# A fused attention and ternary FFN block in fp32: x joins the first tile on VectorE, and w2 is centred ahead of the down products

## What was changed

Four things. The first tile's residual x is no longer added by a product with the identity into PSUM, but by VectorE into a new tile x1_first, which the steps behind it read. w2_centred = w2_scaled - (its gain row) / 512 is formed by VectorE and used for the down products; the copy gain_row, the step neg_mean and the step subtract_mean are gone. x1_first and w2_centred are new SBUF tiles. Calls are put in a new order on all four engines. The diff, from which the declarations of tiles and semaphores are cut:

```diff
@@ -304,8 +304,8 @@
             k_low(0)
             k_low(1)
             k_low(2)
+            k_low(3)
             normalise(0)
-            k_low(3)
             normalise(1)
             v_low(1)
             normalise(2)
@@ -318,11 +318,11 @@
             normalise(9)
             normalise(10)
             normalise(11)
+            w2_scale(0)
             normalise(12)
             normalise(13)
             normalise(14)
             normalise(15)
-            w2_scale(0)
             ln2_power(0)
             w2_scale(1)
             w2_halve()
@@ -399,51 +399,51 @@
             w_high(2, 1)
             v_high(0)
             exponential(0, 0)
-            exponential(0, 1)
             w_high(3, 0)
             w_high(3, 1)
-            v_high(1)
+            exponential(0, 1)
             exponential(1, 0)
             exponential(1, 1)
-            probsT_copy(0)
             weight_sum(0)
+            v_high(1)
             exponential(2, 0)
-            probsT_copy(1)
             exponential(2, 1)
             weight_sum(1)
             exponential(3, 0)
+            probsT_copy(0)
+            probsT_copy(1)
             exponential(3, 1)
             exponential(4, 0)
             exponential(4, 1)
             exponential(5, 0)
             exponential(5, 1)
             exponential(6, 0)
+            exponential(6, 1)
+            exponential(7, 0)
             probsT_copy(2)
             probsT_copy(3)
-            exponential(6, 1)
-            exponential(7, 0)
             exponential(7, 1)
             exponential(8, 0)
             exponential(8, 1)
             exponential(9, 0)
             exponential(9, 1)
-            probsT_copy(5)
             probsT_copy(4)
             exponential(10, 0)
+            probsT_copy(5)
             exponential(10, 1)
             exponential(11, 0)
             probsT_copy(6)
+            probsT_copy(7)
             exponential(11, 1)
             exponential(12, 0)
             exponential(12, 1)
-            probsT_copy(7)
             exponential(13, 0)
             exponential(13, 1)
             exponential(14, 0)
             probsT_copy(8)
             exponential(14, 1)
+            probsT_copy(9)
             exponential(15, 0)
-            probsT_copy(9)
             exponential(15, 1)
             probsT_copy(10)
             probsT_copy(11)
@@ -573,13 +573,23 @@
             def w2_rows():
 
                 dve.wait_ge(w2_summed, 1)
-                nc.vector.tensor_copy(gain_row[:], ps_w2[:, 0:E])
                 nc.vector.tensor_tensor(bias_row[:], ps_w2[:, E:2 * E], b2_row, ALU.add).then_inc(rows_ready, 1)
 
+            def w2_centre():
+
+                dve.wait_ge(w2_gained, 2)
+                dve.wait_ge(w2_summed, 1)
+                nc.vector.scalar_tensor_tensor(out=w2_centred[:], in0=ps_w2[:, 0:E].unsqueeze(1).to_broadcast([P, HC, E]),
+                                               scalar=-1.0 / HID, in1=w2_scaled[:, 0], op0=ALU.mult,
+                                               op1=ALU.add).then_inc(w2_centred_ready, 1)
+
             def ln2(f):
 
                 dve.wait_ge(x1_made, PAIRS * (f + 1))
-                nc.vector.bn_stats(stats2[:, f], ps_x1[f]).then_inc(ln2_step, 1)
+                if f == 0:
+                    nc.vector.tensor_tensor(x1_first[:], ps_x1[0], x_sb[:, 1], ALU.add).then_inc(x_added, 1)
+                    dve.wait_ge(x_added, 1)
+                nc.vector.bn_stats(stats2[:, f], x1_of[f]).then_inc(ln2_step, 1)
 
             def ln2_end(f):
                 dve.wait_ge(ln2_step, 2 * f + 1)
@@ -590,7 +600,7 @@
 
             def norm_h(f):
                 dve.wait_ge(r2_ready, f + 1)
-                nc.vector.tensor_scalar(hn[:, f], ps_x1[f], mv2[:, f, 0:1], r2[:, f:f + 1],
+                nc.vector.tensor_scalar(hn[:, f], x1_of[f], mv2[:, f, 0:1], r2[:, f:f + 1],
                                         ALU.subtract, ALU.mult).then_inc(h_normed, 1)
 
             def affine_h(f):
@@ -601,7 +611,7 @@
 
             def residual(f):
                 dve.wait_ge(rows_ready, 1)
-                nc.vector.tensor_tensor(x_bias[:, f], ps_x1[f], bias_row[:], ALU.add).then_inc(x_bias_ready, 1)
+                nc.vector.tensor_tensor(x_bias[:, f], x1_of[f], bias_row[:], ALU.add).then_inc(x_bias_ready, 1)
 
             def ln3(f):
 
@@ -612,27 +622,18 @@
                 nc.vector.tensor_tensor_reduce(out=diagonal[:, f], in0=ps_gram[f][:, 0:P], in1=ident[:], scale=float(HID),
                                                scalar=sum_sq[:, f:f + 1], op0=ALU.mult, op1=ALU.add,
                                                accum_out=var3[:, f:f + 1]).then_inc(var3_ready, 1)
-                nc.vector.tensor_scalar(neg_mean[:, f:f + 1], ps_gram[f][:, P + 1:P + 2], 1.0 / HID, None,
-                                        ALU.mult).then_inc(mean_ready, 1)
-
-            def subtract_mean(f):
-
-                dve.wait_ge(mean_ready, f + 1)
-                dve.wait_ge(down_made, HC * (f + 1))
-                nc.vector.scalar_tensor_tensor(out=centred[:, f], in0=gain_row[:], scalar=neg_mean[:, f:f + 1],
-                                               in1=ps_down[f], op0=ALU.mult, op1=ALU.add).then_inc(centred_ready, 1)
 
             def output(f):
                 dve.wait_ge(r3_ready, f + 1)
                 dve.wait_ge(x_bias_ready, f + 1)
-                dve.wait_ge(centred_ready, f + 1)
-                nc.vector.scalar_tensor_tensor(out=y[:, f], in0=centred[:, f], scalar=r3[:, f:f + 1],
+                dve.wait_ge(down_made, HC * (f + 1))
+                nc.vector.scalar_tensor_tensor(out=y[:, f], in0=ps_down[f], scalar=r3[:, f:f + 1],
                                                in1=x_bias[:, f], op0=ALU.mult, op1=ALU.add).then_inc(y_ready, 1)
 
+            xT_high(0)
             q_low(0)
-            xT_high(0)
+            xT_low(0)
             xT_high(1)
-            xT_low(0)
             xT_low(1)
             q_low(1)
             k_first()
@@ -642,73 +643,72 @@
             mask_and_max(0)
             qk_copy(2)
             qk_copy(3)
+            q_low(3)
+            mask_and_max(1)
             invert(0)
-            mask_and_max(1)
-            q_low(3)
             v_copy(0)
+            v_copy(1)
             invert(1)
-            v_copy(1)
             mask_and_max(2)
             qk_copy(4)
             qk_copy(5)
             mask_and_max(3)
+            qk_copy(6)
             invert(2)
-            qk_copy(6)
             qk_copy(7)
             mask_and_max(4)
             invert(3)
             mask_and_max(5)
+            mask_and_max(6)
             invert(4)
-            mask_and_max(6)
+            invert(5)
             mask_and_max(7)
-            invert(5)
+            invert(6)
             v_copy(3)
+            v_copy(2)
             mask_and_max(8)
-            v_copy(2)
+            invert(7)
             mask_and_max(9)
-            invert(6)
-            invert(7)
-            weight_means()
             invert(8)
             mask_and_max(10)
+            weight_means()
             mask_and_max(11)
+            weight_gains()
+            weight_scales()
             invert(9)
-            weight_scales()
+            out_copies(0, 4)
+            invert(10)
+            ternary_minus(1)
             mask_and_max(12)
-            out_copies(0, 4)
+            ternary_plus(1)
+            invert(11)
             mask_and_max(13)
-            invert(10)
-            invert(11)
             mask_and_max(14)
-            ternary_minus(0)
+            out_copies(4, 4)
             invert(12)
-            ternary_minus(1)
             mask_and_max(15)
             invert(13)
-            out_copies(4, 4)
+            invert(14)
+            ln2(0)
+            invert(15)
+            ln2_end(0)
+            out_copies(8, 4)
+            ternary_minus(0)
             ternary_plus(0)
-            weight_gains()
-            invert(14)
-            invert(15)
-            ternary_plus(1)
-            out_copies(8, 4)
-            ln2(0)
-            ln2_end(0)
             norm_h(0)
             out_copies(12, 4)
             affine_h(0)
             ln2(1)
             ln2_end(1)
             norm_h(1)
+            affine_h(1)
+            w2_centre()
             w2_rows()
-            affine_h(1)
+            ln3(0)
             residual(0)
-            ln3(0)
+            ln3(1)
             residual(1)
-            subtract_mean(0)
             output(0)
-            ln3(1)
-            subtract_mean(1)
             output(1)
 
         @block.tensor
@@ -787,23 +787,21 @@
                                                 start=kt == 0, stop=kt == k // P - 1)
                 last.then_inc(out_made, 1)
 
-            def add_x(f):
-
-                t = QT - 1 - f
-                if f == 0:
-                    pe.wait_ge(inv_scale_ready, 1)
-                else:
-                    pe.wait_ge(scores_masked, 2 * (PAIRS + 4))
```

(59 more changed lines are left out.)

## The program it belongs to

```python
x = x + attention(layernorm(x), w_qkv, w_out)        # 16 heads of 64, causal
h = layernorm(x, ln1_g, ln1_b)
h = gelu(h @ ternary(w1).T + b1)                     # 128 -> 512, exact gelu
h = layernorm(h, ln2_g, ln2_b)                       # over the 512 hidden features
x = x + h @ ternary(w2).T + b2                       # 512 -> 128
# ternary(w): scale = 1 / clip(mean(|w|), 1e-5); clip(round(w * scale), -1, 1) / scale
```

## The kernel as it stood

| | us |
|---|---|
| median of 3 runs (51.52 to 51.61) | 51.6 |
| the profiled execution | 51.56 |
| its span, slowest core (core 7) | 49.5 |
| spans of the 8 cores | 48.7 to 49.5 |
| PE busy | 43.7 |
| DVE busy | 35.5 |
| ACT busy | 30.7 |
| POOL busy | 26.5 |

### One profiled run, no edit

One profiled execution on the slowest core, in us unless ns is written; L12 is line 12 of the kernel. 1 busy time (PEld: TensorE's weight loads), 2 busy tenths in 40 slices (PEclk: granted clock), 3 DMA queues, 4 the chain that ended last, 5 costly groups with the idle time before them and its releaser, 6 DMA issues.

```text
span 49.5 us, 1216 instructions; the slowest of 8 cores (48.7 to 49.5 us)
## 1 busy us (share of the span) xinstructions
PE 43.7 (88%) x384; PEld 38.1 (77%) x384; DVE 35.5 (72%) x148; ACT 30.7 (62%) x101; POOL 26.5 (53%) x42
## 2 busy tenths in 40 slices
PE   0899999596999999999999999999999999999500
PEld 0899894284858998687999898989888896999300
DVE  0053967379999999999497997988984744856620
ACT  3600550727994979799999999999089107171000
POOL 4705330140499956297807987660999994040400
PEclk9999999999999999999999999999999999999998
DMA  0494799999300000000000000000000000000101
GB/s 0 112 205 98 163 293 316 285 336 337 136 2 0 0 0 13 7 0 7 0 0 0 0 13 0 0 0 0 0 0 0 13 0 0 0 0 0 53 1 52
DMA packets 1573, 3.02 MB, mean 61 GB/s; under 512 B 160, under 2 KB 1056, under 8 KB 1568
## 3 DMA queue, kind: packets, MB, share of 16 engines
q1 hardware_dynamic: 1568, 2.96, 20.6%
HBM read 2.83 MB, written 0.13 MB: 60 GB/s over the span
## 4 chain that ended last, share of the span: by engine, by line
PE 69%; DMA 14%; DVE 4%; SPq 3%; issue 3%; ACT 3%; DVEq 0%
DMA w_sb<-w_qkv 14%; PE bank L770 12%; PE bank L785 12%; PE bank L759 10%; PE bank L806 8%; PE bank L836 4%; PE bank L846 4%; PE bank L830 4%; PE bank L745 3%; PE bank L736 2%; PE bank L737 2%; PE bank L738 2%; PE bank L746 2%; PE bank L747 2%; SPq L226 2%
## 5 line engine op out<-in xcount | busy, mean ns | idle before, releaser
L273 POOL TENSOR_TENSOR probs<-probs,inv_total 128x512 f32<-128x512 f32 (+1 forms) x16 | 13.6, 865 | 9.2 <-DVE inv_total L520 9.1
L368 ACT ACTIVATE probs<-probs,neg_max 128x256 f32<-128x256 f32 (+1 forms) x32 | 14.3, 453 | 1.5 <-DVE neg_max L513 1.5
L513 DVE CUSTOM_DVE_ANT_0 probs<-bank,mask 128x256 f32<-128x256 f32 (+1 forms) x32 | 9.8, 348 | 0.7 <-PE bank L759 0.6
L770 PE MATMUL bank<-ident,probs 128*128 128x128 f32 x48 | 7.5, 279 | 0.0
L759 PE MATMUL bank<-qk 64*128 64x256 f32 (+1 forms) x64 | 6.6, 340 | 0.2 <-DVE qk L504 0.2
L770 PEld LDWEIGHTS bank<-ident,probs 128*128 128x128 f32 x48 | 5.4, 141 | 1.3 <-issue 0.5
L368 ACT ACTIVATION_READ_ACCUMULATOR probs<-probs,neg_max 128x1 f32 x32 | 6.3, 196 | 0.0
L785 PE MATMUL bank<-probsT,v_sb 128*64 128x128 f32 x96 | 6.1, 277 | 0.0
L852 PE MATMUL bank<-ident 128*128 128x128 f32 x24 | 4.7, 370 | 1.4 <-POOL ident L240 1.4
L340 ACT ACTIVATE w_hi<-w_sb 128x128 fp32r<-128x128 f32 (+2 forms) x8 | 2.9, 407 | 4.9 <-DMA w_sb<-w_qkv 4.9
L759 PEld LDWEIGHTS bank<-qk 64*128 64x128 f32 x64 | 4.6, 186 | 1.6 <-DVE qk L504 0.6
(11 more groups left out here) (92 smaller groups left out, 81.3 us busy)
## 6 DMA issues: line engine op xcount, KB each, us to landing
w_sb<-w_qkv SPq DMA_DIRECT2D x1, 768.0 KB, 8.4
wo_sb<-w_out SPq DMA_DIRECT2D x1, 512.0 KB, 9.4
wf_sb<-w_ffn SPq DMA_DIRECT2D x1, 512.0 KB, 10.2
w_sb<-w_qkv SPq DMA_DIRECT2D x2, 192.0 KB, 4.0
w_sb<-w_qkv SPq DMA_DIRECT2D x1, 384.0 KB, 6.7
x_sb<-x SPq DMA_DIRECT2D x1, 128.0 KB, 2.1
out<-y SPq DMA_DIRECT2D x2, 64.0 KB, 1.7
col_sb<-columns SPq DMA_DIRECT2D x1, 71.0 KB, 9.4
```

Source lines behind the costliest of these rows:

```text
L273: nc.gpsimd.tensor_tensor(p_, p_, inv_total[:, s].unsqueeze(2).to_broadcast([P, 2, keys(s)]), ALU.mult).then_inc(probs_ready, 1)
L368: nc.scalar.activation(p_, p_, ACT.Exp, bias=neg_max[:, s, h:h + 1], scale=-1.0, accum_out=total[:, s, h:h + 1]).then_inc(exp_done, 1)
L513: nc.vector.tensor_tensor_reduce(out=probs[:, s, h, 0:k], in0=ps_score[s][h], in1=mask[:, 2 * P - k:], scale=1.0, scalar=MASKED, op0=ALU.a ...
L770: last = nc.tensor.transpose(ps_T[c][:, o:o + P], probs[:, s, h, kt * P:(kt + 1) * P], ident[:])
```

## On the chip

Run time went up by 1.8%.

The changed kernel takes 52.45 us (median of 6 runs, 52.27 to 52.77) against 51.59 us (51.42 to 51.72): the ratio is 1.0175, with a 95% interval of 1.0141 to 1.0209. It is 0.86 us slower. The forecast was 51.3 us, with a range of 50.9 to 51.75 us.

What follows compares the result with a forecast made beforehand. TensorE was taken to bound the kernel from about 12.4 to 46.5 us, then a VectorE tail. Terms 0.48 + 0.22 - 0.2 - 0.2 gave 0.3 us less, 51.3 us, range 50.9 to 51.75 us.

Steps and rivals of the forecast that it cites:

- The sum: Whole kernel: gains of 0.48 and 0.22 us less two waits of 0.2 us each, 0.3 us less, 51.3 us.
- the moved calls: The other reordered calls on the engines: taken as neutral, no cost or gain, since TensorE is fed ahead of need.
- plain saving of one TensorE product: First tile's product of x with the identity leaves TensorE: 0.22 us saved; the second tile's stays.
- The tail: After the last down product: y follows directly without the mean's subtraction, square root ready in time; gain 0.48 us.
- The price of the centring: Extra VectorE pass over w2, about 0.75 us, before the first down product: TensorE waits 0.1 to 0.3, likeliest 0.2 us.
- The early wait: Attention, at project_qk(4): TensorE idles for a copy of v where it used to transpose, transposing later; costs 0.2 us.
- The other side: Last transpositions and out copies some 0.5 us later, wait at project_qk(4) 0.4 us: 51.8 us; 18% for slower overall.

## Review

### Why the prediction was wrong

The forecast was 51.3 us (50.9 to 51.75), 0.3 us faster; measured were 52.45 us, 0.86 us slower.

**The main cause.** In the changed kernel TensorE waits 0.98 us for the first tile's normalised h, because two VectorE passes on the way to it read only SBUF, and each is held up by the pass over w2 that GpSimd runs beside it. The normalisation reads the new tile x1_first in SBUF and took 1.28 us instead of 0.41 us from PSUM, and the ternary pass put ahead of it took 1.41 us instead of 0.75 us. With the last three of GpSimd's passes over w2 held back until the normalisation was done, and nothing else changed, they took 0.34 us and 0.75 us, the wait was gone, and the kernel took 51.44 us. The lengthened normalisation ended 0.08 us after GpSimd's pass in all three kernels where it read SBUF beside one.

**The step that failed.** The sum took the moved calls for neutral, "as TensorE is fed ahead of need", and counted the move of x to VectorE as a plain saving of one TensorE product of 0.22 us. It had no term for the change of source, from PSUM to SBUF, of a pass on the way to the next transposition, nor for the two ternary passes put in front of it. In the kernel before, with only x moved to VectorE, the time rose from 51.56 to 52.31 us. The 0.22 us are real in the new order of calls: a stretch of TensorE's work without a wait in it, from the transpositions behind the first weighing to the start of the third, took 6.06 us with the product (28.56 to 34.62) and 5.84 us without it (28.46 to 34.30). They are small beside the loss. With x moved and the ternary passes put out of the way the kernel took 51.29 us, so the rest of the sum nearly held, though with a term too high and one too low, as told below.

**What the profile before had to show for it.** It held one pass that was held up in this way already, the ternary pass of w2:

```profile
33.27 0.74 DVE L569 SCALAR_TENSOR_TENSOR tern<-wf_sb,over,minus 128x512 f32<-128x512 f32 x1
34.56 0.61 POOL L273 TENSOR_TENSOR probs<-probs,inv_total 128x256 f32<-128x256 f32 x1 [1.43 <-DVE inv_total L520]
34.83 0.89 DVE L569 SCALAR_TENSOR_TENSOR tern<-wf_sb,over,minus 128x512 f32<-128x512 f32 x1
35.13 1.06 POOL L273 TENSOR_TENSOR probs<-probs,inv_total 128x256 f32<-128x256 f32 x1
```

The same pass takes 0.74 us over w1 and 0.89 us over w2. The second began inside a GpSimd pass (L273, normalising probabilities) and ended at 35.72 us, 0.55 us behind that pass's end (35.17 us), and GpSimd's next pass, of the same shape, took 1.06 us instead of 0.61 us. The first tile's normalisation, on the other hand, ran at 0.41 us inside a GpSimd pass of 1.03 us that began 0.07 us ahead of it; it read PSUM. The question to ask was what it would do with an SBUF source. The Trainium skill, SBUF — State Buffer, section Who interferes with whom, says that a VectorE copy or tensor_scalar in a two-port mode takes a pair of SBUF ports shared with GpSimd, that a VectorE instruction with two SBUF inputs contends with a GpSimd one that reads SBUF, and that the one that starts first keeps the pair for its whole instruction. This case's traces agree: the tensor_scalar from SBUF ended 0.08 us behind GpSimd's pass three times, the ternary pass with two SBUF inputs ended 0.55 us behind the end of GpSimd's scaling in the changed kernel (38.15 against 37.60 us), and as far behind the pass over probabilities above, and the tensor_scalar from PSUM was not held up (0.40 and 0.41 us). Both distances are shorter than the 0.34 us and 0.75 us that the passes take undisturbed, so a part of each pass ran beside GpSimd's; which part, no trace here shows.

**The tail: right.** Dropping the subtraction of the mean was to give 0.48 us. From the last down product to the end of y it was 0.93 us before and 0.48 us after, a gain of 0.45 us, and the square root was ready in time, as forecast.

**The price of the centring: too small, and in another place.** The extra VectorE pass over w2 was put at 0.75 us and TensorE's wait at 0.2 us, ahead of the first down product. The pass took 0.68 us and that product did not wait for it. But the FFN products, from the end of the output projection to the last down product, take 6.64 us instead of 6.30 us, 0.34 us more, with the centring alone as in the changed kernel. In the new order, down products no longer stand between the first tile's gram products and the second tile's up products, and TensorE meets the second tile's transposition and first up product too early: on the chain they take 0.29 us and 1.07 us for 0.11 us and 0.89 us before, which is 0.36 us. The centring with its FFN order alone, on the kernel before, took 51.41 us against 51.55 us.

**The early wait: wrong.** Taking a transposition of probabilities away from ahead of the query and key products of pair 4 was to cost 0.2 us. It cost nothing that shows: VectorE's copy of v started 0.1 us earlier (14.49 us), TensorE's products did not wait for it, and the stretch from the scores ahead of this place to the end of the transpositions behind it took 3.58 us against 3.60 us before.

**The other side.** The way named for a slower end was late transpositions of the last steps' probabilities, because GpSimd and VectorE take other work ahead of them; those of the last four steps took 1.09 us in one piece, and TensorE's products had no wait before them. The loss came 2 us later, at the next VectorE result.

**What stays open.** With x on TensorE and the rest of the change kept, the kernel took 51.81 us, 0.4 us more than the centring alone. Some 0.2 us of it is what TensorE still waits for the normalisation, behind the held-up ternary pass: the transposition started 0.56 us after the product ahead of it, against 0.33 us where there was no wait. The rest was not isolated. Nor was x moved to VectorE in the old order of calls with GpSimd held back, so how much of that kernel's 0.75 us is hold-up and how much the addition on the way to the statistics is only read from its trace: the normalisation was 0.64 us longer (1.05 us) and started 0.48 us later.

### What to carry to other kernels

Where an operand moves from PSUM to SBUF, look in the timeline at what GpSimd runs at that moment: a VectorE pass that was untouched from PSUM can be held up for the rest of GpSimd's pass, and the profiles here show it as a longer pass, not as idle time. It is not so for every pass: the statistics of the first tile took 0.29 us from SBUF and from PSUM alike, both inside a GpSimd pass. A difference in length between two equal operations is the sign, and holding the other engine back with one wait is a cheap test. Such a hold-up costs only where the reader of the result has no slack: moving two VectorE passes from just ahead of the awaited one to an earlier place was worth 1.16 us (52.45 to 51.29 us).

### What the hardware showed beyond that

An additional wait made the kernel 1.01 us faster: GpSimd's last three passes over w2 began 1.5 us later and ended 1.0 us later (41.07 against 40.08 us), in 1.04, 1.26 and 0.73 us instead of 1.24, 1.59 and 0.73 us. So the passes were longer on both sides when they ran side by side, and here doing the two engines' work one after the other cost less.
